# Attention writes and scores times values as three split fp32r products instead of one fp32 product

**Profiler page.** How to read it: one execution, slowest core, us unless ns; L and a number is a source line. 1 busy time by engine, 2 the same in 40 slices (tenths; PEclk the granted TensorE clock), 3 DMA queues, 4 the chain that set the end, 5 groups by cost and what they waited for, 6 DMA issues and landing times. The chain is left out here.

```text
span 1554.7 us, 35145 instructions
## 1 busy us (share of the span) xinstructions
PE 1395.6 (90%) x9238; PEld 1233.5 (79%) x9239; DVE 995.8 (64%) x3185; ACT 734.1 (47%) x1848; POOL 511.2 (33%) x554
## 2 busy tenths in 40 slices
PE   4889883899999999439999999996999999999997
PEld 3678772567666667328999999986999999999997
DVE  2545543566666666457777777765777777777776
ACT  2434542676666666215555555552433433433432
POOL 2334330146666666700000000003434434444432
PEclk9769986699999999659999999997999999999999
DMA  9548875455444445312333333323333333333332
GB/s 193 115 96 214 229 206 150 114 161 160 152 147 150 145 142 167 113 56 87 103 102 101 103 102 104 104 86 91 94 100 94 103 99 94 99 104 94 104 100 54
DMA packets 189257, 187.82 MB, mean 121 GB/s; under 512 B 26766, under 2 KB 180284, under 8 KB 189212
## 3 DMA queue, kind: packets, MB, share of 16 engines
q1 hardware_dynamic: 157788, 141.22, 31.7%
q0 software_dynamic: 19328, 37.51, 8.8%
q10 hardware_dynamic: 12096, 8.54, 2.2%
HBM read 105.43 MB, written 81.75 MB: 120 GB/s over the span
## 5 line engine op out<-in xcount | busy, mean ns | idle before, releaser
L1582 ACT ACTIVATE sgs<-ps_g 128x512 f32<-128x512 f32 x135 | 80.6, 597 | 281.9 <-PE ps_u L42 281.9
L1558 POOL DMA_INDIRECT yy<-ys,sluc x180 | 186.7, 1037 | 79.7 <-issue 43.0
L850 POOL DMA_INDIRECT xs<-x2r,slu x180 | 176.5, 980 | 108.2 <-DVE slu L1097 64.2
L1554 POOL COPY sluc<-gidx 128x4 uint32 (+1 forms) x45 | 9.5, 211 | 586.2 <-DVE gidx L1606 395.0
L1687 PE MATMUL ps_d<-late,ph 128*128 128x384 f32 x540 | 156.1, 358 | 1.8 <-DVE oo L1645 1.8
L42 PE MATMUL ps_g<-xah,late 128*128 128x256 f32 x540 | 143.0, 286 | 11.8 <-DVE xbh L1620 11.8
L1627 DVE TENSOR_TENSOR pm<-sgs,ps_u 128x512 f32<-128x512 f32 x135 | 92.9, 688 | 79.2 <-ACT sgs L1582 64.4
L42 PE MATMUL ps_u<-xah,late 128*128 128x256 f32 x540 | 141.8, 284 | 0.0
L1689 PE MATMUL ps_d<-late,pl 128*128 128x192 f32 x540 | 135.2, 250 | 0.0
L42 PEld LDWEIGHTS ps_g<-xah,late 128*128 128x128 f32 x540 | 104.0, 193 | 12.1 <-DVE xbh L1620 12.1
L42 PE MATMUL ps_g<-xbh,late 128*128 128x256 f32 x540 | 109.4, 284 | 0.0
(11 more groups left out here) (299 smaller groups left out, 4093.1 us busy)
## 6 DMA issues: line engine op xcount, KB each, us to landing
xt<-xs SPq DMA_DIRECT2D x186, 96.0 KB
ys<-y SPq DMA_DIRECT2D x186, 96.0 KB
img<-in_x SPq DMA_DIRECT2D x48, 196.0 KB
img<-in_x SPq DMA_DIRECT2D x48, 189.0 KB
h<-hbuf SPq DMA_DIRECT2D x45, 192.0 KB
kqvo<-kqvo SPq DMA_DIRECT2D x45, 192.0 KB
h<-h2s SPq DMA_DIRECT2D x45, 192.0 KB
h2c<-h SPq DMA_DIRECT2D x45, 192.0 KB
```

The costliest lines, as they stand in the source:

```text
L850: nc.gpsimd.indirect_dma_start(scratch["xs"], bass.IndirectOffsetOnAxis(ap=slu[b][:, j:j + 1], axis=0), x2r[b][:, j // 2, :], None).then_i ...
L1554: nc.gpsimd.tensor_copy(slu[b][:, :], gidx[:, bass.ds(c, 1), :].rearrange("p c k -> p (c k)")).then_inc(s_slu, 1)
L1558: nc.gpsimd.indirect_dma_start(yy[b][:, j, :], None, scratch["ys"], bass.IndirectOffsetOnAxis(ap=slu[b][:, j:j + 1], axis=0)).then_inc(s_y ...
L1582: nc.scalar.activation(sg[m][:, :], ps_g[m][:, :], ACT.Silu).then_inc(s_sg, 1)
```

**Starting point.**

| what | value |
|---|---|
| median of three runs | 1553.57 us (1542.47 to 1555.4) |
| profiled execution, its own time | 1556.52 us |
| its span | 1554.7 us |
| mean granted TensorE clock | 0.927 |
| PE busy | 1395.6 us (90%) |
| PEld (weight loads) busy | 1233.5 us (79%) |
| DVE busy | 995.8 us (64%) |
| ACT busy | 734.1 us (47%) |
| POOL busy | 511.2 us (33%) |
| first and last matmul of `ps_o` (`attend`) start | 282.6 and 631.7 us |

**Computes.**

```python
def step(fw, inp):
    q_t, k0_t, v0_t, g0_t = inp
    retrieved = jnp.einsum('bhk,hkv->bhv', q_t, fw)
    write = (WRITE_STRENGTH * g0_t)[:, None, None] * (k0_t[:, :, None] * v0_t[:, None, :])
    fw_new = DECAY * fw + jax.lax.stop_gradient(write)
    return (fw_new, retrieved)
...
return x + retrieved @ w_out.T
...
h = h + attn(layernorm(h)); h = h + ffn(layernorm(h))
```

**Patch.** The keys, the values and the masked scores are each split on chip: ScalarE copies them to an fp32r tile (the leading part), VectorE subtracts that from the fp32 tile (the rest). Each of the two products of `writes` and of the two halves of scores times values becomes lead x lead, lead x rest and rest x lead. The transfer of the next table into `kqvo` no longer waits for `attend` but for the key transposes and the table's split, since the matmuls read the split copies.

```diff
             def tables(c, b, r):
-                sp.wait_ge(s_om, free(c))
+                sp.wait_ge(s_kTp, free(c))
+                sp.wait_ge(s_kvl, free(c))
...
+            def table_lead(c, b, r):
+                act.wait_ge(s_k_in[b], 16 * r + 16)
+                act.wait_ge(s_om, free(c))
+                nc.scalar.activation(kvh[b][:, :], kqvo[b][:, :], ACT.Copy).then_inc(s_kvh, 1)
+
+            def score_lead(c, b, r):
+                act.wait_ge(s_sc, done(c))
+                act.wait_ge(s_om, free(c))
+                nc.scalar.activation(sch[b][:, :], sc[b][:, :], ACT.Copy).then_inc(s_sch, 1)
...
-            pipeline(act, NCH, RING, [(1, normed1), (5, normed2), (2, decay_state), (1, residual_own), (1, x1_columns),
+            pipeline(act, NCH, RING, [(3, score_lead), (1, normed1), (5, normed2), (2, decay_state), (1, residual_own), (1, table_lead), (1, x1_columns),
...
+            def table_rest(c, b, r):
+                dve.wait_ge(s_kvh, done(c))
+                nc.vector.tensor_tensor(kvl[b][:, :], kqvo[b][:, :], kvh[b][:, :].bitcast(F32), ALU.subtract).then_inc(s_kvl, 1)
+
+            def score_rest(c, b, r):
+                dve.wait_ge(s_sch, done(c))
+                nc.vector.tensor_tensor(scl[b][:, :], sc[b][:, :], sch[b][:, :].bitcast(F32), ALU.subtract).then_inc(s_scl, 1)
+
             def masked(c, b, r):
                 dve.wait_ge(s_scp, done(c))
+                dve.wait_ge(s_scl, free(c))
...
-            pipeline(dve, NCH, RING, [(1, shift1), (5, shift2), (7, load_chunk), (4, residual), (7, load_sum), (0, stats1),
+            pipeline(dve, NCH, RING, [(1, shift1), (5, shift2), (2, table_rest), (3, score_rest), (7, load_chunk), (4, residual), (7, load_sum), (0, stats1),
...
             def attend(c, b, r):
-                pe.wait_ge(s_sc, done(c))
+                pe.wait_ge(s_scl, done(c))
...
-                       [(sc[b][:, t], kqvo[b][:, D:2 * D]), (x1a[b][:, t], Ma[b][:, :]), (x1b[b][:, t], Mb[b][:, :])])
+                       [(sch[b][:, t], kvh[b][:, D:2 * D]), (sch[b][:, t], kvl[b][:, D:2 * D]),
+                        (scl[b][:, t], kvh[b][:, D:2 * D]), (x1a[b][:, t], Ma[b][:, :]), (x1b[b][:, t], Mb[b][:, :])])
...
             def writes(c, b, r):
-                pe.wait_ge(s_k_in[b], 16 * r + 16)
+                pe.wait_ge(s_kvl, done(c))
                 pe.wait_ge(s_M, done(c - 1))
-                mm(nc, ps_m[:, 0:D], [(kqvo[b][:, 0:DA], kqvo[b][:, D:2 * D])])
-                mm(nc, ps_m[0:DB, D:2 * D], [(kqvo[b][:, DA:D], kqvo[b][:, D:2 * D])]).then_inc(s_mp, 1)
+                vh, vl = kvh[b][:, D:2 * D], kvl[b][:, D:2 * D]
+                for out, k in ((ps_m[:, 0:D], slice(0, DA)), (ps_m[0:DB, D:2 * D], slice(DA, D))):
+                    last = mm(nc, out, [(kvh[b][:, k], vh), (kvh[b][:, k], vl), (kvl[b][:, k], vh)])
+                last.then_inc(s_mp, 1)
```

More of the change, by code:

```diff
@@ L702, in tokens @@
         kqvo = ring("kqvo", [P, 2 * D])
+        kvh = ring("kvh", [P, 2 * D], F32R)
+        kvl = ring("kvl", [P, 2 * D], F32R)
         sc = ring("sc", [P, 2 * P])
+        sch = ring("sch", [P, 2 * P], F32R)
+        scl = ring("scl", [P, 2 * P], F32R)
         Ma = ring("Ma", [DA, D])
@@ L740, in tokens @@
         s_scp, s_sc = sem("score_product"), sem("scores")
+        s_kvh, s_kvl = sem("tables_lead"), sem("tables_rest")
+        s_sch, s_scl = sem("scores_lead"), sem("scores_rest")
         s_om, s_mp = sem("attention_product"), sem("write_product")
@@ L857, in _ @@
         def _(act):
-            for s in (s_x1T, s_x2T, s_x2r, s_Ms, s_x1, s_hx, s_x2, s_kT):
+            for s in (s_x1T, s_x2T, s_x2r, s_Ms, s_x1, s_hx, s_x2, s_kT, s_kvh, s_sch):
                 act.sem_inc(s, RING)
@@ L945, in _ @@
             for s in (s_nb1, s_nb2, s_st1, s_ag1, s_ve1, s_sc, s_M, s_h2, s_st2, s_ag2, s_ve2, s_lg, s_mx, s_ix,
-                      s_oh, s_ohs, s_ld, s_pb8, s_prod, s_slf, s_slot):
+                      s_oh, s_ohs, s_ld, s_pb8, s_prod, s_slf, s_slot, s_kvl, s_scl):
                 dve.sem_inc(s, RING)
```

**After the run.** The kernel now needs 5.4% more time.

The kernel became slower: 1636.78 us (1629.53 to 1637.14, four runs) against 1552.91 us (median of four runs of the kernel before), a ratio of 1.0542 with a 95% interval of 1.0486 to 1.0599.

A forecast was written before the change was run, and what follows sets the result against it. The prediction took TensorE to bound the tokens stage: 1.66 us removed and 1.08 us added per chunk, about 0.6 us saved, 27 us over 45 chunks, a few us lost to GpSimd; forecast 1529 us, range 1513 to 1550.

The forecast's parts named there:

- TensorE bounds the stage: Tokens stage: TensorE is the limit, busy 39.94 of 40 us at granted clock 1.00; VectorE has 28.88 us.
- Twelve split products at 0.09 us each, so 0.6 us less per chunk: Writes and scores times values, TensorE: 1.66 us removed, 1.08 us added per chunk; 27 us gained over 45 chunks.
- The clock as it was: Tokens stage, TensorE: unwritten assumption that durations read at granted clock 1.00 still hold after the change; no size given.
- Added work on ScalarE and VectorE fits, and its place a step ahead is safe: Tokens stage: splits add 0.9 us per chunk and engine; VectorE 6.2 and ScalarE 5.8 us stay below TensorE's 6.8.
- GpSimd's issue gaps: Tokens stage: gaps between GpSimd's scatters leave less room than its 5.0 us per chunk suggests, losing a few us of 27.
- The strongest way to the other side: Tokens stage: VectorE, looping with GpSimd, paces; TensorE waits, its clock falls; 8 us chunks, about 1580 us; slower: chance 0.11.

**Why the prediction was wrong.**

The main cause is TensorE's granted clock. In 200 us of the tokens stage it was 0.94 before and 0.70 after, while TensorE's records show it busy for all of the 200 us. About six of every seven chunks now took 10.20 us at a mean clock of 0.67, so about two thirds of the time at the lower of the two levels; before, chunks took 7.38 us at the full clock and about one in three 8.89 us. That this came from TensorE's own sequence of products, and not from the new splits, waits and transfers around it, is shown by two runs. With every split, wait and transfer of the change kept and only TensorE's products put back to fp32, the clock was 0.94 and the time 1550.19 us, the same as the 1556.19 us of the kernel before beside it. With the change kept and one fp32 product of 256 columns that nobody reads added per chunk, the clock was 1.00 and the time 1537.49 us instead of 1636.78. So split products can run at the full clock, and their kind alone does not lower it.

Point by point:

- *TensorE bounds the stage.* Right, before and after (busy for 199.72 and for 200.00 of 200 us); the time was lost in its clock, not in a wait for another engine.
- *Twelve split products at 0.09 us each, so 0.6 us less per chunk.* Too optimistic by half. The 0.09 us was read between a product of 192 columns and one of 384. In a row of three at the full clock the first stands 0.18 to 0.20 us from the second and the others 0.11 us apart, or 0.09 us with 64 weight columns. Scores times values of one half take 0.40 to 0.42 us split, against 0.33 to 0.42 us in fp32: no gain. The two writes take 0.69 instead of 1.00 us. So the twelve took 0.40 + 0.42 + 0.69 = 1.51 us and not 1.08. With the clock held, the chunk is 7.08 instead of 7.38 us, 0.30 us less or 13.5 us over 45 chunks, not 27.
- *The clock as it was.* This step failed, and it was never written as a step: the sum took durations at granted clock 1.00 and assumed that lighter work would run at the same level. Its rows of the stage lie between 351 and 400 us, where the clock was 1.00. From 406 us on the kernel before already lost its clock in about every third chunk: 8.89 us instead of 7.38, and a granted clock of 0.91 to 0.96 in each stretch of 40 us from 400 to 560 us. The full clock was not a property of the stage, and after the change it fell to 0.70; that is the term that turned a gain into a loss of 84 us.
- *Added work on ScalarE and VectorE fits, and its place a step ahead is safe.* Right as to the time: with these copies and subtractions in place but fp32 products, the kernel took 1550.19 us. They cost 0.7 to 0.8 us per chunk and engine, not 0.9 (VectorE's busy time went from 995.8 to 1028.4 us over 45 chunks, ScalarE's from 734.1 to 768.3). GpSimd's issue gaps took nothing from TensorE: with one product added per chunk and the clock at 1.00 it was busy for 200.00 of 200 us. The view of waits shows VectorE held for 3.4 us per chunk by the new copy of the scores after the change, which looks like the cause; with fp32 products the same wait was 1.6 us and cost nothing. Whether the loop can hold a pace below 7.38 us was not tried; only single chunks of 7.08 us ran, between longer ones.
- *The strongest way to the other side* named a falling clock, but as a consequence of VectorE pacing the chunks, at 8 us a chunk and 1580 us, with a chance of 0.11 for all slower outcomes. The clock fell without any wait of TensorE in the records, and most chunks took 10.2 us.

The two parts of the change differ. With the writes put back to fp32 alone the kernel took 1567.98 us at a clock of 0.93 in the stage; with scores times values put back alone, 1628.13 us at 0.70 (one run each). So splitting the writes brings the low clock: it is the part that removes TensorE time, 0.31 us per chunk.

The Trainium skill, page "TensorE: Matmul & The Clock Gate", Part 1, says that the clock has two states, that the lower is the default and that activity releases it. The trace agrees on the two levels: the same form of product stands 0.21 and 0.11 us apart within one chunk. The Trainium skill, in the section "HAM oscillation — how this bites in real kernels" of that page, describes a clock that swings because TensorE waits for transfers. Here it swings with no idle TensorE in the records, 200.00 of 200.00 us busy; the measurement decides, and full busy digits were no sign of a steady clock.

Still open is what exactly in a chunk makes the clock fall. Three added products of 9 columns, 0.59 us together, brought the clock to 0.90 and the time to 1588.56 us in one run, where one of 256 columns, 0.44 us, brought 1.00 and 1537.49 us. By the chunk's length at the full clock, the clock of the stage was 0.70 at 7.08 us (the change), 0.94 at 7.38 (the kernel before), 1.00 at 7.53 (the wide product added) and 0.90 at 7.75 (the three small ones). So more work does not simply give more clock. Two pairs of runs have about the same length and other products: with only scores times values split, 7.40 us and 0.93, beside the 7.38 and 0.94 of the kernel before; with only the writes split, 7.06 us and 0.70, beside the 7.08 and 0.70 of the change. That speaks for the length of the chunk and against the kind of product, but no run added a wide and a small product of the same length, so whether the width of the added product or the length decides there was not tested.

**What to carry to other kernels.**

A saving on TensorE that is worth 13.5 us at the full clock cost 84 us here, as it took TensorE's clock down. So read a stage of mixed small and large products by its granted clock first, over the whole stage and not over one good stretch: where it is below 1.00 already, as here with 0.94, work removed from TensorE may be paid back at the lower level. A long wait on an engine that does not bound the stage proves little; put the suspected products back with all waits kept, and see which of the two moves the time. Price a product from a row of its own neighbours: 192 columns cost 0.09 us beside a 384-column product and 0.11 us among equals.

**What the runs showed of the hardware that was not expected.**

Adding work made the kernel faster: one product more per chunk, whose result nobody reads, took 99 us off the changed kernel and left it 1.1% below the kernel before. And the clock can swing in step with a loop: in about six of every seven chunks it fell in the score products and rose in the first half of `attend`, 10.20 us per turn, with TensorE never idle in the records.
